# Two attention masks per tile: a bytewise step, an XOR-AND and a shift in place of an AND and an XOR-AND

**Profile.** The page is one execution under the profiler, slowest core; times in us unless marked ns, Lnnn a source line. Parts: engine busy times, 40 slices in busy tenths (PEclk is TensorE's granted clock), DMA queues, the critical chain, the costliest instruction groups (busy, mean ns, idle before and its releaser), DMA issues.

```text
span 1179.6 us, 32667 instructions
## 1 busy us (share of the span) xinstructions
PE 1115.0 (95%) x13120; PEld 949.9 (81%) x13120; DVE 968.2 (82%) x1802; ACT 830.4 (70%) x695; POOL 1.6 (0%) x8
## 2 busy tenths in 40 slices
PE   6989999898989898989999998999998999999996
PEld 2339999898989898989844445999998999999542
DVE  4758989899898989898687316899899899898675
ACT  1159998989898889898234228888788788785551
POOL 0000000000000000000000000000000000000000
PEclk9999999999999899999999998999999999999999
DMA  8761111101010111010230111010010010000412
GB/s 352 294 268 46 39 38 37 40 33 43 6 44 29 38 38 38 38 39 3 64 116 36 71 38 54 19 38 21 20 38 21 20 34 24 20 20 2 143 43 99
DMA packets 21000, 70.94 MB, mean 60 GB/s; under 512 B 2776, under 2 KB 3672, under 8 KB 16216
## 3 DMA queue, kind: packets, MB, share of 16 engines
q1 hardware_dynamic: 20848, 68.66, 15.9%
HBM read 60.07 MB, written 8.59 MB: 58 GB/s over the span
## 4 chain that ended last, share of the span: by engine, by line
PE 80%; DVE 10%; ACT 5%; issue 4%; DMA 1%; DVEq 0%; SPq 0%; ACTq 0%
PE psum L1025 37%; PE psum L1017 14%; PE psum L1021 8%; PE psum L994 7%; PE psum L1095 4%; ACT steps L444 3%; PE psum L974 2%; PE psum L1159 2%; DVE arena L733 2%; PE psum L1136 2%; DVE num L744 2%; PE psum L1059 2%; DVE arena L730 1%; DVE prod L690 1%; DVE step_v L702 1%
## 5 line engine op out<-in xcount | busy, mean ns | idle before, releaser
L444 ACT ACTIVATE steps<-arena,thr_unit 128x1024 fp8e4<-128x1024 f32 (+1 forms) x464 | 667.9, 1517 | 29.8 <-DVE arena L733 29.6
L1025 PE MATMUL psum<-arena 128*128 128x99 bf16 (+1 forms) x8192 | 603.5, 229 | 12.7 <-DVE arena L733 8.1
L1025 PEld LDWEIGHTS psum<-arena 128*128 128x128 fp8e4 x8192 | 562.1, 98 | 15.3 <-issue 14.1
L1017 PE MATMUL psum<-arena 128*128 128x198 bf16 x2048 | 316.9, 252 | 28.3 <-DVE arena L733 24.8
L1021 PE MATMUL psum<-arena,near 128*128 128x99 bf16 x2048 | 301.3, 211 | 0.0
L730 DVE TENSOR_TENSOR arena<-steps,near 128x256 uint32<-128x256 uint32 (+1 forms) x464 | 246.8, 534 | 38.4 <-ACT steps L444 27.2
L1017 PEld LDWEIGHTS psum<-arena 128*128 128x128 fp8e4 x2048 | 203.3, 99 | 30.9 <-issue 30.0
L1021 PEld LDWEIGHTS psum<-arena,near 128*128 128x128 fp8e4 x2048 | 201.6, 98 | 0.0
L733 DVE SCALAR_TENSOR_TENSOR arena<-steps,near 128x256 uint32<-128x256 uint32 (+1 forms) x368 | 183.2, 498 | 0.0
L744 DVE TENSOR_REDUCE num<-psum 128x132 f32<-128x396 f32 (+1 forms) x256 | 134.0, 564 | 45.3 <-PE psum L1025 42.4
L994 PE MATMUL psum<-w_proj,feat 128*128 128x512 f32 x256 | 116.0, 607 | 10.4 <-DMA feat<-xT 10.4
(11 more groups left out here) (75 smaller groups left out, 587.7 us busy)
## 6 DMA issues: line engine op xcount, KB each, us to landing
arena<-adjT SPq DMA_DIRECT2D x16, 1024.0 KB, 8.7
arena<-rows SPq DMA_DIRECT2D x16, 1024.0 KB, 4.9
arena<-rows SPq DMA_DIRECT2D x16, 512.0 KB, 3.8
feat<-xT SPq DMA_DIRECT2D x4, 1024.0 KB, 11.0
arena<-x SPq DMA_DIRECT2D x16, 256.0 KB, 2.7
x_keep<-arena SPq DMA_DIRECT2D x16, 256.0 KB, 2.1
arena<-x_keep SPq DMA_DIRECT2D x16, 256.0 KB, 2.8
out<-arena SPq DMA_DIRECT2D x16, 256.0 KB, 2.1
```

The costliest lines, as they stand in the source:

```text
L444: nc.scalar.activation(steps[:, lay.step_slot[use], 0:lay.W], row(lay, s % 2), ACT.Sigmoid, bias=thr_unit[:, s % 2, 0, t:t + 1], scale=BIG ...
L1017: nc.tensor.matmul(bank_out(lay, it, 0, 2), masks(lay, t % MASK_SLOTS, 0)[:, at], src.rearrange("p m c -> p (m c)"), start=first, stop=(t ...
L1025: last = nc.tensor.matmul(bank_out(lay, it, m, m + 1), masks(lay, t % MASK_SLOTS, m)[:, at], src[:, m, :], start=(first and m == 0), stop= ...
```

**Old kernel.**

- median of 3 runs: 1178.93 us (1178.76 to 1181.03)
- span of the profiled execution: 1179.6 us
- its busy time: PE, PEld, DVE, ACT: 1115.0, 949.9, 968.2, 830.4 us
- PE and DVE busy in 190 to 560 us (layer 0's units): 348.45, 340.55 of 370 us
- PE and DVE busy in 760 to 1090 us (layer 1's units): 321.90, 301.46 of 330 us
- first mask (L730), layer 0: 128x512 uint32, two inputs: 680 ns each
- second mask (L733), layer 0: 128x512 uint32, two inputs: 681 ns each
- a VectorE pass with one input, 128x512 f32 (L871): 427 ns each
- PE idle before L1017, put down to masks (L733): 24.8 us, 7 times, longest 3.6

**Reference program.**

```python
scores = score1[:, :, None] + score2[:, None, :]
scores = leaky_relu(scores, 0.2) + (1.0 - adj)[None] * MASK_VAL
hidden = einsum('hij,jhd->ihd', softmax(scores), seq)          # layer 0
e   = leaky_relu(e_src[:, :, None] + e_dst[:, None, :], 0.2)
e   = where(adj[None] > 0, e, NEG)
h   = einsum('hnm,hmd->hnd', softmax(e), Wh)                   # layer 1
```

**Patch.** The step becomes uint8, 255 or 0: ScalarE uses Identity with a large scale instead of Sigmoid, VectorE's compare multiplies by 255. The adjacency holds -2 instead of -1. The first mask is (step XOR sign bits) AND adjacency, which gives 2, -0 or 0; the second is the sign bit of the first, shifted by one, which gives 2 too. Each has a semaphore of its own. The second mask of tile t-1 is issued behind the first mask of tile t, and TensorE waits for both. The whole tiles of layer 0 are now the six multiples of 3; their second factor is turned in sign once.

```diff
-L0 = Layer("l0", 16, 2, (4, 9, 14), (0, 2, 4, 6, 8, 10, 12, 14))
+L0 = Layer("l0", 16, 2, (4, 9, 14), tuple(range(0, T, 3)))
...
-                                         row(lay, s % 2), ACT.Sigmoid,
-                                         bias=thr_unit[:, s % 2, 0, t:t + 1], scale=BIG, saturate=False)\
+                                         row(lay, s % 2), ACT.Identity,
+                                         bias=thr_unit[:, s % 2, 0, t:t + 1], scale=BIG)\
...
-                                            None, ALU.is_ge, saturate=False)\
+                                            255.0, ALU.is_ge, ALU.mult)\
...
-                    last = nc.vector.tensor_tensor(masks(lay, slot, 0).bitcast(u32), src.bitcast(u32),
-                                                   near(lay, s, t).bitcast(u32), ALU.bitwise_and)
-                    if t not in lay.whole_tiles:
-                        last = nc.vector.scalar_tensor_tensor(
-                            out=masks(lay, slot, 1).bitcast(u32), in0=src.bitcast(u32), scalar=MINUS8,
-                            in1=near(lay, s, t).bitcast(u32), op0=ALU.bitwise_xor, op1=ALU.bitwise_and)
-                    last.then_inc(S[n, "masks_made"], 1)
+                    nc.vector.scalar_tensor_tensor(
+                        out=masks(lay, slot, 0).bitcast(u32), in0=src.bitcast(u32), scalar=SIGNS,
+                        in1=near(lay, s, t).bitcast(u32), op0=ALU.bitwise_xor, op1=ALU.bitwise_and)\
+                        .then_inc(S[n, "first_made"], 1)
+
+                def second(q, s, t):
+
+                    if t in lay.whole_tiles:
+                        return
+                    slot = t % MASK_SLOTS
+                    dve.wait_ge(S[n, "first_made"], T * SB * q + (T * s + t + 1 + MASKS0))
+                    dve.sem_inc(dve_gate, 1)
+                    nc.vector.tensor_scalar(masks(lay, slot, 1).bitcast(u32), masks(lay, slot, 0).bitcast(u32),
+                                            SIGNS, 1, ALU.bitwise_and, ALU.logical_shift_right)\
+                        .then_inc(S[n, "second_made"], 1)
...
                         mask(q, s, t)
+                        if t >= 1:
+                            second(q, s, t - 1)
...
+                    second(q, s, T - 1)
...
                 for t in range(EARLY):
                     mask(0, 0, t)
+                    if t >= 1:
+                        second(0, 0, t - 1)
...
                 def masks_wait(q, s, t):
-                    pe.wait_ge(S[n, "masks_made"],
+
+                    pe.wait_ge(S[n, "first_made"],
                                T * SB * q + (T * s + t + 1 + MASKS0))
                     pe.sem_inc(pe_gate, 1)
+                    done = len([c for c in lay.split_tiles if c <= t])
+                    if done:
+                        split = len(lay.split_tiles)
+                        pe.wait_ge(S[n, "second_made"], split * SB * q + (split * s + done))
+                        pe.sem_inc(pe_gate, 1)
```

More of the change, by code:

```diff
@@ L45 @@
 BIG = 2.0 ** 80
-TIE = 60.0
-MINUS8 = 0xB8B8B8B8
+SIGNS = 0x80808080
+MINUS_TWO = 192.0
 LIFT = 64.0
@@ L83, in __init__ @@
         self.scalar_tiles = [t for t in range(T) if t not in vector_tiles]
+        self.split_tiles = [t for t in range(T) if t not in whole_tiles]
         self.step_slot, self.step_last = slot_rounds(len(self.scalar_tiles) * body_units, STEP_SLOTS)
@@ L109, in gat_kernel @@
     X = mybir.AxisListType.X
-    f32, bf16, f8, u32 = dt.float32, dt.bfloat16, dt.float8e4, dt.uint32
+    f32, bf16, f8, u32, u8 = dt.float32, dt.bfloat16, dt.float8e4, dt.uint32, dt.uint8
     RMAX = bass.bass_isa.ReduceOp.max
@@ L140, in gat_kernel @@
         wa = sb("wa", [P, 2, KT, 32], f32)
-        steps = sb("steps", [P, STEP_SLOTS, N], f8)
+        steps = sb("steps", [P, STEP_SLOTS, N], u8)
         before_steps = steps[:, STEP_SLOTS - 2:, :].rearrange("p s n -> p (s n)").bitcast(f32)
@@ L153, in gat_kernel @@
         prod = sb("prod", [P, 1056], f32)
-        step_v = sb("step_v", [P, N], f8)
+        step_v = sb("step_v", [P, N], u8)
         num = sb("num", [P, 1056], f32)
@@ L209, in gat_kernel @@
                          "row_loaded0", "row_loaded1", "thr_made", "step_made",
-                         "compare_made", "masks_made", "mask_slots_free", "acc_ready", "acc_free",
+                         "compare_made", "first_made", "second_made", "mask_slots_free", "acc_ready", "acc_free",
                          "norm_order", "hid_made"):
@@ L311, in later_rows @@
                     for s in range(2):
-                        sp.wait_ge(S[lay.name, "masks_made"], 2 * T * q + (T * s - T + MASKS0))
+                        sp.wait_ge(S[lay.name, "first_made"], 2 * T * q + (T * s - T + MASKS0))
                         load_row(lay, q, s)
@@ L440, in compare @@
                     last_tile = last // len(mine) * T + mine[last % len(mine)]
-                    act.wait_ge(S[n, "masks_made"],
+                    act.wait_ge(S[n, "first_made"],
                                 T * lay.SB * q + (last_tile + 1 + MASKS0))
@@ L618, in factors @@
                 thr_t = thrv(lay).rearrange("p h m t -> p m t h")
-                nc.vector.tensor_scalar(thr_t[:, 0], b_v, BIG, TIE, ALU.mult, ALU.add)
+                nc.vector.tensor_scalar(thr_t[:, 0], b_v, BIG, None, ALU.mult)
                 link(nc.vector.tensor_scalar(thr_t[:, 1], b_v, -1.0, None, ALU.mult))
@@ L637, in convert_adj @@
                 dve.wait_ge(adj_in_done[s], 16 * (t // ADJ_SLOTS + 1))
-                nc.vector.tensor_scalar(near8[:, t, :], adj_in[:, s, :], 0.0, -1.0, ALU.is_gt, ALU.mult,
-                                        saturate=False).then_inc(adj_made, 1)
+                nc.vector.tensor_scalar(near8[:, t, :].bitcast(u8), adj_in[:, s, :], 0.0, MINUS_TWO,
+                                        ALU.is_gt, ALU.mult).then_inc(adj_made, 1)
             def enc_min(t):
@@ L699, in compare @@
                     last_tile = T * s + (mine[mine.index(t) - 1] - (T if t == mine[0] else 0))
-                    dve.wait_ge(S[n, "masks_made"], T * SB * q + (last_tile + 1 + MASKS0))
+                    dve.wait_ge(S[n, "first_made"], T * SB * q + (last_tile + 1 + MASKS0))
                     dve.sem_inc(dve_gate, 1)
@@ L768, in normalise @@
                     if step == 1:
-                        nc.vector.tensor_tensor(dn, nv[:, :, 0, :], nv[:, :, 1, :], ALU.subtract)\
+                        nc.vector.tensor_tensor(dn, nv[:, :, 0, :], nv[:, :, 1, :], ALU.add)\
                             .then_inc(S[n, "norm_order"], 1)
@@ L800, in unit @@
                                   SB * q + (s + 1 + FIRST_SHARES), BUILD_AT.index(t))
+                    second(q, s, T - 1)
                 def start():
-                    dve.sem_inc(S[n, "masks_made"], MASKS0)
+                    dve.sem_inc(S[n, "first_made"], MASKS0)
                     dve.sem_inc(S[n, "acc_free"], BANKS)
                     dve.wait_ge(S[n, "exps_made"], 2)
+                    if lay.whole_tiles:
+                        turned = bb(lay)[:, 0:T:3, :, 1]
+                        link(nc.vector.tensor_scalar(turned, turned, -1.0, None, ALU.mult))
                     thresholds(0, 0)
```

**Forecast.** The prediction took TensorE, running almost without a gap, as the bound where the change acts. Its terms, -20 + 25 + 16 + 3 + 4 = +28 us, gave 1206 us, range 1188 to 1222.

**Effect.** New time over old: 1.0359, so slower.

The changed kernel takes 1222.13 us (1220.94 to 1225.7) against 1178.88 us (1178.76 to 1181.03): 1.0359 times the time before, 95% interval 1.0335 to 1.0382. It is 43 us slower.

The account below looks back on a forecast made before the run.

Parts of the forecast that it names:

- The mechanism: At unit boundaries TensorE's first block waits for tile 2's second mask, now issued behind the drains of the unit before.
- Saved by two whole tiles fewer per unit: Two tiles a unit change from whole (2.09 us) to split (1.45 us) on TensorE, in 16 units: 20 us saved.
- Pauses in layer 0: TensorE stands still 3 us at each of eight unit boundaries inside layer 0's loop body: 25 us added.
- Pauses in layer 1: TensorE waits 1.3 us for the second mask at each of 12 unit boundaries in layer 1: 16 us added.
- Late start of each layer: Each layer starts later with the changed kernel: 3 us added in all.
- Lower clock after the new pauses: A lower clock after the new pauses adds perhaps 4 us.
- Boundaries between loop rounds: TensorE already idles some 3.6 us at layer 0's boundaries between loop rounds, which covers the new wait: nothing added.
- The forecast's way to the other side: Lighter VectorE removes 25 us of TensorE's mask waits between rounds, new pauses cost half: about 1160 us; faster 0.07.

**Why the prediction was right, and where its sum was short.**

The forecast was 1206 us, slower, within 1188 to 1222; 1222.13 us were measured, which is the upper edge of that range. The mechanism was the one forecast. That the range held is in part luck: the sum gave 28 us, and 43 came.

The main cause: the second mask of tile 2 was moved behind the drains of the unit before, and TensorE's first block waits for it. A bank can be drained only when TensorE has ended it, so at every unit boundary inside a loop body TensorE must stand still for the last drain, the compare (layer 0), the mask of tile 3 and this second mask. With that one instruction put back ahead of the drains, and all else as changed, the kernel takes 1171.2 us instead of 1222.1: the order costs 51 us, more than the whole loss of 43.

Term by term, in the profiled executions:

- Saved by two whole tiles fewer per unit: forecast 20 us, from the 0.64 us between a whole and a split tile. At the full clock a unit of layer 0 takes 27.18 instead of 28.42 us, 19.8 us in 16 units; and eight whole tiles instead of six cost 18.8 us where the pauses were absent. Right.
- Pauses in layer 0: forecast 8 of 3 us, 25 us; measured 8 of 3.13 us, and each also loses the 0.16 us by which two units overlapped before: 26.4 us. With tile 2 made a whole tile in layer 0, TensorE's idle time there fell from 57.8 to 29.7 us. Right.
- Pauses in layer 1: forecast 12 of 1.3 us, 16 us; measured 12 of 1.53 us, and the same overlap: 20.3 us. Right in kind, 4 us short.
- Late start of each layer: forecast 3 us. TensorE's wait before the first unit grew from 3.48 to 5.42 us in layer 0, which began 2.1 us later, and from 4.59 to 5.04 us in layer 1. The same second mask is behind the first of these: with tile 2 whole, the wait in layer 0 was 3.29 us. Right.
- Lower clock after the new pauses: forecast "perhaps 4" us, from no row. This is the term that was furthest off: layer 0's units lost 23.3 instead of 12.3 us to it, 10.9 us more before rounding, and layer 1's 0.4 us more. Six of the eight new pauses of 3.13 us were followed by the lower clock, none of the twelve of 1.53 us. The trace of the kernel before had the price: there a unit behind a pause of 3.3 to 3.7 us took 1.2 to 2.8 us longer than the 28.42 us of the others.
- Boundaries between loop rounds: the forecast let the standing pause there cover the new wait. It did: with the second mask put back ahead of the drains, the seven pauses of layer 0 still sum to 27.2 us. But in the changed kernel they sum to 27.3 us instead of 24.8, and layer 1's three to 9.3 instead of 8.1. The sum had nothing for these 3.6 us, and the order is not their cause.

Layer 0 then closes: 26.4 + 2.5 + 10.9 + 2.1 - 19.8 = 22.1 us, against 22.0 us measured. In layer 1, 20.3 us of pauses, 1.2 of longer pauses between rounds, 0.5 at the start and 0.4 of clock make 22.4, against 22.3.

The forecast's way to the other side was a lighter VectorE that removes TensorE's pauses between loop rounds. It fell: VectorE was busy 47 us less, and these pauses did not shrink. They are not made by VectorE's load. In the run with the second mask put back, TensorE ended its unit at about 325.9 us, the masks that it needed were done at 323.4 and the drains at 327.2, and it started at 329.66. No run was aimed at what ends this pause, but the traces' DMA records point to the loading of instructions. In all five kernels, at each of the ten pauses between rounds, a transfer of 16 KB on the instruction queue begins within 1 us of the pause's start, and TensorE starts 2.1 to 2.6 us after that transfer has ended, whether the pause is 2.5 or 4.3 us long. None of the twenty new pauses inside the loop bodies of the changed kernel has such a transfer. That it is the cause is not shown.

The Trainium skill, "TensorE: Matmul & The Clock Gate", section "Part 1: The HAM clock gate (the "warmup" mystery)", names the two clock levels and calls the cost of warming up less than 1% of a typical kernel's span. Here it is larger, since the clock falls again at most of the longer pauses: in the units of the two layers the lower clock cost some 18 of 1179.6 us before (1.5%) and 29 of 1223.9 us after (2.4%).

**What to carry to other kernels.**

When an instruction is deferred by one step in an in-order engine, look at what stands between its old and its new place at the boundary of a round: here it was a drain that waits for the very engine that waits for the deferred result. A pause of 3 us on a busy TensorE has to be priced with the clock that follows, read from pauses of the same length that the profile already has. The saving that was real is that of fewer columns: with one exception in the order of issue the kernel took 1171 us, 1% less than before the change, but with the eight whole tiles of before it took 1190 us, 0.8% more. Whether six whole tiles would have paid with the old second mask too was not run.

**What the runs showed of the hardware that was not expected.**

In the changed kernel the lower clock did not follow each pause: six of eight at 3.13 us, six of seven at 3.7 to 4.3 us, none of twelve at 1.53 us, and each time it lasted 3.4 or 6.8 us. In layer 1 of the kernel before it followed a pause of 2.53 us, and did not follow one of 2.61 us. In five kernels, all 50 pauses of TensorE between loop rounds ended 2.1 to 2.6 us after a 16 KB transfer of instructions. A second semaphore wait in each tile cost TensorE nothing that can be seen: with the pauses taken out, a unit of layer 1 takes 21.94 us from start to start, as before the change.
